# Mixtures of experts: route weights spread by broadcasting DMAs into a ring of four buffers, in place of a bf16 pass of TensorE per unit and batch

**Trace summary.** The page is one execution under the profiler, slowest core; times in us unless marked ns, Lnnn a source line. Parts: engine busy times, 40 slices in busy tenths (PEclk is TensorE's granted clock), DMA queues, the critical chain, the costliest instruction groups (busy, mean ns, idle before and its releaser), DMA issues. The chain is left out here.

```text
span 1257.2 us, 19737 instructions
## 1 busy us (share of the span) xinstructions
PE 1006.9 (80%) x4878; PEld 695.3 (55%) x4878; DVE 962.1 (77%) x1799; ACT 775.6 (62%) x2017; POOL 315.9 (25%) x480
## 2 busy tenths in 40 slices
PE   4167777576897438888637999999999996699998
PEld 2011111255675325555436888888888885577775
DVE  8379999867787838888885777777777776688886
ACT  3279999644443439999434666666666664444444
POOL 6000000123211510000353343343343333212120
PEclk8655555575998659999858999999999998699999
DMA  2678440000000162230000000000000000000001
GB/s 73 96 107 288 50 42 0 0 1 1 1 0 0 31 107 31 27 31 0 1 1 0 1 1 1 0 0 0 0 0 0 0 1 1 0 1 0 0 0 33
DMA packets 27540, 29.14 MB, mean 23 GB/s; under 512 B 3643, under 2 KB 26735, under 8 KB 27119
## 3 DMA queue, kind: packets, MB, share of 16 engines
q1 hardware_dynamic: 27503, 28.70, 13.0%
HBM read 22.14 MB, written 6.55 MB: 23 GB/s over the span
## 5 line engine op out<-in xcount | busy, mean ns | idle before, releaser
L499 ACT ACTIVATE banks<-banks,ah_minus_max 128x512 f32<-128x512 f32 x256 | 171.2, 1373 | 27.6 <-DVE ah_minus_max L485 27.6
L485 DVE TENSOR_REDUCE ah_minus_max<-banks 128x1024 f32 x128 | 156.0, 1224 | 41.2 <-PE banks L470 30.7
L470 PE MATMUL banks<-a_k_stack,a_q_stack 96*128 x256 | 131.5, 620 | 68.6 <-ACT banks L499 38.1
L1577 POOL TENSOR_SCALAR e_probs<-e_probs,e_inverse 128x589 f32<-128x589 f32 x128 | 97.5, 762 | 227.2 <-DVE e_inverse L1818 227.2
L499 ACT ACTIVATION_READ_ACCUMULATOR banks<-banks,ah_minus_max x256 | 153.8, 920 | 0.0
L1740 ACT ACTIVATE e_probs<-banks,e_minus_max 128x589 f32<-128x589 f32 x128 | 95.8, 749 | 62.6 <-DVE e_minus_max L1822 62.6
L470 PEld LDWEIGHTS banks<-a_k_stack,a_q_stack 96*128 x256 | 26.9, 105 | 173.3 <-issue 170.4
L1321 ACT ACTIVATE dh_probs<-banks,dh_minus_max 128x256 f32<-128x256 f32 x256 | 117.9, 477 | 5.3 <-DVE dh_minus_max L1287 4.5
L1831 DVE TENSOR_TENSOR e_turned_low<-banks,e_turned_high 128x512 fp32r<-128x512 f32 x128 | 88.4, 691 | 32.1 <-ACT e_turned_high L1751 29.5
L1287 DVE TENSOR_REDUCE dh_minus_max<-banks 128x1024 f32 (+1 forms) x64 | 78.2, 1223 | 37.4 <-PE banks L1213 36.1
L1822 DVE TENSOR_REDUCE e_minus_max<-banks 128x1 f32<-128x589 f32 x128 | 97.7, 763 | 4.0 <-PE banks L1612 3.9
(11 more groups left out here) (347 smaller groups left out, 2697.4 us busy)
## 6 DMA issues: line engine op xcount, KB each, us to landing
k_w<-in_w SPq DMA_DIRECT2D x1, 3280.0 KB, 22.9
split_scratch<-a_split_parts SPq DMA_DIRECT2D x8, 384.0 KB, 9.6
a_q_stack<-split_scratch SPq DMA_DIRECT2D x24, 128.0 KB
a_k_stack<-split_scratch SPq DMA_DIRECT2D x24, 128.0 KB
d_q_stack<-split_scratch SPq DMA_DIRECT2D x24, 128.0 KB
k_w<-in_w SPq DMA_DIRECT2D x1, 2048.0 KB, 13.7
k_w<-in_w SPq DMA_DIRECT2D x1, 1992.0 KB, 9.2
split_scratch<-d_split_parts SPq DMA_DIRECT2D x4, 384.0 KB, 5.8
```

Of the source, the lines that this page charges most:

```text
L470: last = pe.matmul(k.ps[:, 2 * i + j, :], k.q_stack[0:KROWS, b % 2, bass.ds(head, 1), q * P:(q + 1) * P] .rearrange("p a t -> p (a t)"), k ...
L485: dve.tensor_reduce(minus_max[:, bass.ds(pair * 2 + i // 2, 1), 2 * (i % 2):2 * (i % 2) + 2] .rearrange("p a q -> p (a q)"), k.ps[:, 2 * i ...
L499: last = act.activation(k.ps[:, 2 * i + j, :], k.ps[:, 2 * i + j, :], ACT.Exp, bias=minus_max[:, bass.ds(head, 1), q:q + 1] .rearrange("p ...
L1577: pool.tensor_scalar(at, at, inverse[:, q:q + 1], 1.0, ALU.mult, ALU.mult).then_inc(sem["normed"], 1)
```

**Starting point.**

| what | value |
|---|---|
| time, median of 3 runs | 1250.18 us (1247.21 to 1251.02) |
| span of the profiled execution | 1257.2 us, mean granted clock of TensorE 0.840 |
| busy over the span: TensorE, VectorE, ScalarE, GpSimd | 80%, 77%, 62%, 25% |
| DMA over the span | 29.14 MB, mean 23 GB/s |
| stretch 1150 to 1200 us (second mixture): TensorE, VectorE, ScalarE, GpSimd busy | 50.00, 41.46, 24.33, 11.06 us; granted clock 1.00; DMA 0 GB/s |
| second mixture: the four steps on the route parts (L598 to L601) | start 1091.81, last one ends 1094.15 us |
| second mixture: copies of the turned route (L987) | 1094.90 to 1096.94 us |
| second mixture: first batch of unit 1, gate matmul (L904), first inner (L1014) | 1097.00 us, 1101.24 us |
| granted clock 1095 to 1100 us, 1100 to 1110 us | 0.50, 0.99 |
| store of the output (256 KB), median from issue to landing | 2.5 us |

**Task.**

```python
shared = silu(x @ ws_gate) * (x @ ws_up) @ ws_down
scores = sigmoid(x @ gate_w.T)
topk_w, topk_idx = top_k(scores, TOP_K)
topk_w = topk_w / (topk_w.sum(-1, keepdims=True) + 1e-20) * 2.5
route = zeros((T, E)).at[arange(T)[:, None], topk_idx].set(topk_w)
g = einsum('th,ehm->etm', x, w_gate)
u = einsum('th,ehm->etm', x, w_up)
eo = einsum('etm,emh->eth', silu(g) * u, w_down)
out = einsum('te,eth->th', route, eo) + shared
```

**Change tried.** The route weights are transposed in f32 (32 rows, one matmul pass of transposes per 128 tokens), copied to SBUF, and stored to a scratch tensor in DRAM. For each unit two DMAs then read the two experts' rows (4 x 512 f32, 8 KB each) and broadcast each to 64 partitions of `route_wide`, a ring of four buffers of 128 x 4 x 512 f32 (1 MB). VectorE multiplies with the ring buffer in place of the PSUM bank. The matmul against `sel`, that table, the bf16 identity and the split into three parts are gone. The four PSUM banks of gate and up are used in a fixed order instead of a rotation by three, and TensorE's waits follow that order. VectorE's loop over units has four units to a turn.

```diff
 def route_vector(dve, k, r):
-    step(dve.scalar_tensor_tensor(r.route[:, :, 0:e], r.chosen[:, :, :], SCALE, ...))
-    step(dve.tensor_copy(r.parts[:, :, 0, :], r.route[:, :, :]))
-    step(dve.tensor_tensor(r.rest[:, :, :], r.route[:, :, :], r.parts[:, :, 0, :], ALU.subtract))
-    step(dve.tensor_copy(r.parts[:, :, 1, :], r.rest[:, :, :]))
-    dve.tensor_tensor(r.parts[:, :, 2, :], r.rest[:, :, :], r.parts[:, :, 1, :],
-                      ALU.subtract).then_inc(r.parts_ready, 1)
+    dve.scalar_tensor_tensor(r.route[:, :, 0:e], r.chosen[:, :, :], SCALE, ...).then_inc(r.chosen_ready, 1)

 def route_tensor_turn(pe, k, r, b, bank):
-    out = k.ps[:, bank, :].bitcast(BF16)
     for q in range(QT):
-        last = pe.transpose(out[0:ROUTE_ROWS, q * P:(q + 1) * P],
-                            r.parts[:, b * QT + q, :, :].rearrange("p c e -> p (c e)"), k.ident16[:, :])
+        last = pe.transpose(k.ps[0:SLOT_E, bank, q * P:(q + 1) * P], r.route[:, b * QT + q, :], k.ident[:, :])

 # moe, TensorE
-                    slots = [(3 * b + i) % 4 for i in range(3)]
-                    pe.wait_ge(inner_ready, n - 1)
-                    gate_up(b, buf, 0, slots[0], gate_done)
-                    pe.wait_ge(silu_done, n)
-                    gate_up(b, buf, 1, slots[1], up_done)
-                    pe.wait_ge(up_used, n)
-                    pe.matmul(k.ps[:, slots[2], :],
-                              k.sel[0:ROUTE_ROWS, bass.ds(p - 1, 1), :].rearrange("r a c -> r (a c)"),
-                              k.routeT[0:ROUTE_ROWS, b, :], start=True, stop=True).then_inc(routed, 1)
+                    slot = 2 * (b % 2)
+                    pe.wait_ge(silu_done, n - 1)
+                    gate_up(b, buf, 0, slot, gate_done)
+                    pe.wait_ge(up_used, n - 1)
+                    gate_up(b, buf, 1, slot + 1, up_done)

 # moe, ScalarE
-                act.copy(k.routeT[0:ROUTE_ROWS, b, :],
-                         k.ps[:, b, :].bitcast(BF16)[0:ROUTE_ROWS, 0:S]).then_inc(r.ready, 1)
+                act.copy(k.routeT[:, b, :], k.ps[0:SLOT_E, b, :]).then_inc(r.ready, 1)

 # moe, VectorE
-            def unit(p):
+            def unit(turn, i):
                 for b in range(B):
-                    n = p * B + b
+                    n = (turn * ROUTE_RING + i + 1) * B + b
...
                     low_part(n - 1, (b + 3) % B)
-                    dve.wait_ge(routed, n + 1 - B)
+                    if b == 0:
+                        dve.wait_ge(route_loaded[i], turn * 32 + 32)
                     dve.wait_ge(up_used, n + 1)
                     dve.wait_ge(inner_low_ready, n - 1)
-                    dve.tensor_tensor(inner[:, b % 2, :], gated[:, b % 2, :], k.ps[:, (3 * b + 2) % 4, :],
+                    dve.tensor_tensor(inner[:, b % 2, :], gated[:, b % 2, :], route_wide[:, i, b, :],
                                       ALU.mult).then_inc(inner_ready, 1)
...
-            with dve.Fori(1, units) as p:
-                unit(p)
+            with dve.Fori(0, TURNS) as turn:
+                for i in range(ROUTE_RING):
+                    unit(turn, i)

 # moe, SyncE
+            for b in range(B):
+                sp.wait_ge(r.ready, b + 1)
+                sp.dma_start(route_dram[:, b, :], k.routeT[:, b, :]).then_inc(route_stored, 16)
+            sp.wait_ge(route_stored, 16 * B)
+            for p in range(1, units):
+                i = (p - 1) % ROUTE_RING
+                if p > ROUTE_RING:
+                    sp.wait_ge(inner_ready, (p - ROUTE_RING + 1) * B)
+                for half in range(2):
+                    sp.dma_start(route_wide[64 * half:64 * half + 64, i, :, :],
+                                 route_dram[2 * (p - 1) + half].partition_broadcast(64)
+                                 ).then_inc(route_loaded[i], 16)

 # attn0_heads, SyncE
-            sp.dma_start(k.sel[:, :, :], k.sel_dram).then_inc(k.side_loaded, 16)
-            sp.dma_start(k.ident16[:, :], k.ident16_dram).then_inc(k.side_loaded, 16)
```

More of the change, by code:

```diff
@@ L36 @@
 EPS = 1e-5
-BF16_ONE = 0x3F80
 PARTS = 3
@@ L42 @@
 SLOT_E = 32
-ROUTE_ROWS = PARTS * SLOT_E
+ROUTE_RING = 4
 COLS = {}
@@ L531, in __init__ @@
         self.step = m.sem("route_step")
-        self.parts_ready = m.sem("route_parts_ready")
+        self.chosen_ready = m.sem("route_chosen_ready")
         self.turned = m.sem("route_turned")
@@ L541, in __init__ @@
         self.route = m.sb("route", [P, T, SLOT_E])
-        self.rest = m.sb("route_rest", [P, T, SLOT_E])
-        self.parts = m.sb("route_parts", [P, T, PARTS, SLOT_E], BF16)
         if groups:
@@ L594, in route_vector @@
     step(dve.reciprocal(r.inverse[:, :], r.total[:, :]))
-    step(dve.scalar_tensor_tensor(r.route[:, :, 0:e], r.chosen[:, :, :], SCALE,
-                                  r.inverse[:, :].unsqueeze(2).broadcast_to([P, T, e]), ALU.mult, ALU.mult))
-    step(dve.tensor_copy(r.parts[:, :, 0, :], r.route[:, :, :]))
-    step(dve.tensor_tensor(r.rest[:, :, :], r.route[:, :, :], r.parts[:, :, 0, :], ALU.subtract))
-    step(dve.tensor_copy(r.parts[:, :, 1, :], r.rest[:, :, :]))
-    dve.tensor_tensor(r.parts[:, :, 2, :], r.rest[:, :, :], r.parts[:, :, 1, :],
-                      ALU.subtract).then_inc(r.parts_ready, 1)
+    dve.scalar_tensor_tensor(r.route[:, :, 0:e], r.chosen[:, :, :], SCALE,
+                             r.inverse[:, :].unsqueeze(2).broadcast_to([P, T, e]), ALU.mult,
+                             ALU.mult).then_inc(r.chosen_ready, 1)
 def route_tensor_logits(pe, k, r, gate, xT, b, bank):
@@ L706, in _ @@
                                   ALU.mult).then_inc(sem["q_ready"], 1)
-            dve.wait_ge(k.side_loaded, 48)
+            dve.wait_ge(k.side_loaded, 16)
             dve.wait_ge(sem["beta_ready"], 2)
@@ L851, in moe @@
         yT = m.sb("yT", [P, B, S])
-        gate_done, up_done, routed = m.sem("gate_done"), m.sem("up_done"), m.sem("routed")
+        route_wide = m.sb("route_wide", [P, ROUTE_RING, B, S])
+        route_dram = k.route_dram[1 if store else 0]
+        gate_done, up_done, route_stored = m.sem("gate_done"), m.sem("up_done"), m.sem("route_stored")
+        route_loaded = [m.sem(f"route_loaded{i}") for i in range(ROUTE_RING)]
         silu_done, up_used, inner_ready = m.sem("silu_done"), m.sem("up_used"), m.sem("inner_ready")
@@ L859, in moe @@
         PAIRS = (units - 1) // 2
+        TURNS = (units - 1) // ROUTE_RING
         @block.gpsimd
@@ L938, in _ @@
                     down_step(b - 2, b - 2, 0, True)
-            pe.wait_ge(r.parts_ready, 1)
+            pe.wait_ge(r.chosen_ready, 1)
             pe.wait_ge(silu_done, B)
@@ L971, in unit @@
                     act.wait_ge(inner_ready, n - 1)
-                    act.activation(gated[:, b % 2, :], k.ps[:, (3 * b) % 4, :], ACT.Silu).then_inc(silu_done, 1)
+                    act.activation(gated[:, b % 2, :], k.ps[:, 2 * (b % 2), :], ACT.Silu).then_inc(silu_done, 1)
                     high_part(n - 1, (b + 3) % B, True)
@@ L1001, in low_part @@
                                   ALU.subtract).then_inc(inner_low_ready, 1)
-            def unit(p):
+            def unit(turn, i):
                 for b in range(B):
-                    n = p * B + b
+                    n = (turn * ROUTE_RING + i + 1) * B + b
                     dve.wait_ge(silu_done, n + 1)
                     dve.wait_ge(up_done, n + 1)
-                    dve.tensor_tensor(gated[:, b % 2, :], gated[:, b % 2, :], k.ps[:, (3 * b + 1) % 4, :],
+                    dve.tensor_tensor(gated[:, b % 2, :], gated[:, b % 2, :], k.ps[:, 2 * (b % 2) + 1, :],
                                       ALU.mult).then_inc(up_used, 1)
                     low_part(n - 1, (b + 3) % B)
-                    dve.wait_ge(routed, n + 1 - B)
+                    if b == 0:
+                        dve.wait_ge(route_loaded[i], turn * 32 + 32)
                     dve.wait_ge(up_used, n + 1)
                     dve.wait_ge(inner_low_ready, n - 1)
-                    dve.tensor_tensor(inner[:, b % 2, :], gated[:, b % 2, :], k.ps[:, (3 * b + 2) % 4, :],
+                    dve.tensor_tensor(inner[:, b % 2, :], gated[:, b % 2, :], route_wide[:, i, b, :],
                                       ALU.mult).then_inc(inner_ready, 1)
@@ L1952, in _, with decoder @@
                 route_scalar_scores(act, k, r, b, 4 + b)
-def decoder(nc, x, ctx_token, ctxT, side, w, cols, rows, ident, ident16, sel, out):
+def decoder(nc, x, ctx_token, ctxT, side, w, cols, rows, ident, out):
     k = Kept()
@@ L1959, in decoder @@
     k.w_dram, k.cols_dram, k.rows_dram, k.ident_dram = w, cols, rows, ident
-    k.ident16_dram, k.sel_dram, k.out_dram = ident16.bitcast(BF16), sel.bitcast(BF16), out
+    k.out_dram = out
+    k.route_dram = nc.dram_tensor("route_scratch", [2, SLOT_E, B, S], F32).ap()
     k.scratch = nc.dram_tensor("split_scratch", [2, B, PARTS, P, S], BF16).ap()
@@ L1969, in decoder @@
         k.ident = m.sb("ident", [P, P])
```

(6 more changed lines are left out.)

**Forecast.** The prediction took TensorE to bound the routed units. From 1250 us it subtracted 20 us for the shorter batches and added 7 us for the later starts of two layers: 1237 us, range 1228 to 1247.

**After the run.** Faster: a run takes 0.71% less time than it did.

| | time, median | ratio to before, 95% interval |
|---|---|---|
| before (15 runs) | 1252.14 us (1247.21 to 1260.72) | 1 |
| the changed kernel (15 runs) | 1244.34 us (1240.7 to 1250.35) | 0.9929 (0.9908 to 0.9950) |

A forecast was written before the change was run, and what follows sets the result against it.

The forecast's parts named there:

- TensorE sets the pace with ten passes, and nine would take 2.07 us: Routed units: TensorE is always busy, ten passes take 2.30 us a batch, 0.23 a pass; nine take 2.07 us.
- The loop inner, high, low, inner: VectorE's tightest loop in a routed batch: steps of 0.75, some 0.69 and 0.60 us, 2.04 us, just under TensorE's 2.07.
- collisions with GpSimd cost 0.02 us: Routed batches: collisions with GpSimd cost a little, so 2.09 us a batch is taken instead of 2.07.
- 20 us in all: Gain of the routed units: 0.21 us a batch over 96 batches (64 and 32).
- The start of a mixture loses 2 to 5 us, 7 us in both: Start of each layer: a store and a 1 MB broadcast load delay the first inner; 2 to 5 us each, 7 for two.
- the 143 of the forecast: Start of each layer: the 1 MB broadcast load runs at 143 GB/s, as 3280 KB in 22.9 us, and takes 7.3 us.
- The later loads hide: Routed units after the start: loads need 1 MB in 8.3 us, have a lead of four units, and hide.
- The rival: Ring loads: broadcast at 27 GB/s, 24 loads of at least 20 us each, kernel near 1500 us; chance of slower 0.09.

**Why the prediction was right in its direction and 7 us too hopeful.**

The forecast was 1237 us, the changed kernel takes 1244.34. Of these 7 us, 2 are the base: the kernel before took 1250.18 us in the three runs known then and 1252.14 us in fifteen. The forecast gain was 13 us, the measured one 8.9.

The main cause of the gain is the pass of TensorE that went. TensorE set the pace of the routed units (in 115 us VectorE waited 14.6 us for it and 5.4 for ScalarE), so without that pass each batch fell from 2.30 us towards nine passes, 2.04 us. With one matmul per batch put back and the DMA ring kept, the kernel took 1252.44 us, a ratio of 1.0014 (0.9989 to 1.0038) to the kernel before, and the gain was gone. The gain stayed small for two reasons: the batch stopped at 2.14 us, because VectorE and GpSimd hold each other up, and each mixture starts later, because its first route weights go through DRAM.

Point by point:

- **TensorE sets the pace with ten passes, and nine would take 2.07 us.** Right. With GpSimd's splits left out the batch took 2.04 us, a little less than forecast, since a matmul of this kind takes 0.227 us here (ten of them 2.27). The batch of before took 2.30 us with the bf16 pass of 96 rows, the banks rotated by three and VectorE's loop of one unit a turn; which of these cost the 0.03 us was not tried.
- **The loop inner, high, low, inner (the product with the route, its high and its low part, the next product) takes 2.04 us and stays just under it; collisions with GpSimd cost 0.02 us, so 2.09 us a batch and 20 us in all.** This is the step that failed, in the size of its last term. The loop took 1.98 us where nothing collided (0.72, 0.65 and 0.61), better than forecast, but the collisions cost 0.10 us a batch: 2.14 us in steady state. In the traces the 31 and 63 steps between the first and the last inner became 4.0 and 9.7 us shorter, 13.7 us in place of 20. The 0.02 us was a guess from the trace of before, where only the low part was stretched beside GpSimd (15 of 66 over 0.72 us, none over 0.78). I did not ask what the change of operand would do: the product with the route read PSUM before and reads SBUF now, so VectorE has two operations with two SBUF inputs per batch. In the second mixture 21 of 64 such products and 21 of 66 low parts took more than 0.72 us, up to 0.95, and they lie in the loop that is now nearly as long as TensorE's nine passes. With GpSimd's splits left out no such operation was stretched in the second mixture, and the kernel took 1236.34 us in place of 1244.34. With the splits kept and that one operand read from PSUM again (the route left out) it took 1235.33 us; the low part still ran beside GpSimd there, but always started first and was not stretched. With the later ring loads left out, so that no DMA ran beside the batches, it stayed at 1243.95 us.
- The Trainium skill, SBUF — State Buffer, section "SBUF: two separate sides", says that a VectorE operation with two SBUF inputs and a GpSimd operation that reads SBUF share a port pair that the first one holds for its whole instruction. By that rule both engines should lose, and the traces agree: GpSimd's cast of 128x128 took 0.76 us where it had taken 0.29. They agree less in the length. In the changed kernel 61 of the 196 low parts and products with the route took more than 0.72 us; each had started while a GpSimd operation was under way, and had grown by 0.12 to 0.15 us less than what was left of it. At 1114.77 us a GpSimd cast had 0.35 us to go, and the low part took 0.89 us, 0.21 more than its 0.68, where a block to the end of the cast would give 1.03. None of the 96 products with up, which read PSUM, took more than 0.69 us, though 20 of them ran beside GpSimd. The same section says that DMA and engine ports do not contend, and the run without later loads agrees (the product took 739 ns on average without them, 749 with them).
- **The start of a mixture loses 2 to 5 us, 7 us in both.** Right in its range, at its upper end. From the route's product to the first inner it took 3.8 and 4.1 us more, 7.9 us in all. The restart came on top. In the second mixture TensorE ran two batches ahead, stood still for 3.7 us, and came back at a granted clock of 0.50 from 1097.5 to 1100.3 us, which is 1.2 GHz; the third step took 3.14 us there and 3.64 in the first mixture, in place of 2.14. So by the traces a mixture lost nearly 5 us, and both some 9.5 in place of 7 (an estimate: the first and last inner lie 1.7 us further apart than at the steady pace). The steady pace alone then won 0.16 x 94 = 15 us in place of 20. (3280 KB in 22.9 us are 147 GB/s and not the 143 of the forecast, 0.2 us in its 7.3.) With the first loads started before the route was known, both mixtures were 6.6 and 6.5 us shorter in the trace and the kernel took 1234.96 us.
- **The later loads hide.** Right. VectorE waited once per mixture for a load, at its start. The rival, a broadcast no faster than the load of the 512 KB table of before (19.2 us, 27 GB/s), did not occur: 512 KB landed in 6.5 us, and a stretch of loads moved 216 GB/s.

By the two traces 7.9 us are lost up to the first inner and 13.7 won after it, and the mixtures are 5.9 us shorter, each term rounded by itself. Nearly all of it lies in the second mixture with its 64 batches (155.25 us before, 149.63 after, from the route's product to the last inner); the first with 32 only just paid for its start (83.32 and 83.08). The timed runs gave 8.9 us (6.3 to 11.5). The other 3 us stay open. They are not the loads that the change removed, since with those put back the ratio was the same (0.9926), and the single trace of before can't place them: in the seven traces of the changed kernel and its variants the stages ahead of the first mixture spread by 10 us from one execution to another. The same remainder shows with the tenth pass put back: by the traces its two mixtures are 5.4 us longer than before, by the timed runs the kernel only 1.8.

**What to carry to other kernels.**

When an operand is moved from PSUM to SBUF, count again which of VectorE's operations have two SBUF inputs and what GpSimd reads at the same time: here that one operand cost 0.10 us in each batch of 2.14, two fifths of the 0.26 us that the change freed there (2.30 to 2.04). It cost nothing as long as TensorE was the slower (ten passes) and everything once the loop through VectorE and ScalarE came within 0.1 us of TensorE's cycle (1.98 against 2.04). The gain grows with the number of batches and the late start does not: 32 batches only just paid for it here, 64 won 5.6 us. A broadcast that goes through DRAM hides in steady state, but its first use stands on the path once per stage, at about 6.5 us here, and data that are known late can't be fetched early.

**What the runs showed of the hardware that was not expected.**

- A VectorE operation on 128x512 f32 with two SBUF inputs grew from 0.68 to as much as 0.98 us beside GpSimd, and the GpSimd operations grew too (0.29 to 0.76 us, 0.47 to 0.97). With one input in PSUM the product stayed at 0.68 us. Which of the two grew depended on which had started first, by margins as small as 0.03 us, and all 61 stretched VectorE operations of the changed kernel had come second and had grown by what was left of the GpSimd operation, less 0.12 to 0.15 us.
- Reading one 8 KB row of DRAM 64 times in a DMA was not slow: 512 KB landed in 6.5 us with several such DMAs in flight, and together they moved 216 GB/s.
- TensorE's granted clock was 1.00 when it stopped for 3.7 us and 0.50 when it started again, and it stayed there for about 2.8 us.
